# Chunks of 12, 12, 16 and 24, three row blocks side by side at the start, and products taken more pairs behind the casts

### What is the reference?

```
# x [8192,128], adj [8192,8192], W1 [128,16], W2 [16,128,128], b [16,128], all float32
node = x @ W1                                  # [8192,16]
hw   = einsum('nc,kcf->nkf', x, W2)
mix  = einsum('nk,nkf->nf', node, hw)          # [8192,128]
y    = x + relu(adj @ mix + node @ b)
out  = (y - mean(y)) / sqrt(var(y) + 1e-5)     # over the last axis
```

### What does the change do?

Chunks become 12, 12, 16 and 24 tiles. In the first chunk the pairs of row blocks 0, 1 and 2 are taken side by side, one pair of columns for all three blocks in turn, so 18 pairs use the first 12 tiles in the order in which they are made; then block 3 follows alone, as before. The loops count half pairs. The lead ahead of pair 0 is 14 steps, the next 24 steps come every 1.5 half pairs (a tile in 1.5 pairs), the others every 6 half pairs (a tile in 6 pairs). Products are taken 3 half pairs behind at first, rising by one for every 8 half pairs up to 14. The scaled products have three buffers in place of two, xT two in place of three. At the start W1 and the first x columns come in one DMA, ScalarE makes all four high parts of W2, GpSimd two and VectorE two of the low parts, and VectorE splits the first two halves of x. The second half's node product has a bank of its own.

```
-CHUNKS = (8, 16, 16, 24)
+CHUNKS = (12, 12, 16, 24)
-XS = 3
+XS = 2
-LEAD = 22
-EARLY = 54
-BEHIND = 7
-AHEAD = 1
-WARM = 8
+LEAD = 14
+EARLY = LEAD + 2 * CHUNKS[0]
+BEHIND = 14
+WARM = 7
+SB = 3
+AHEAD = 2
...
+    where = [(0, blk, 2 * n) for n in range(CHUNKS[0] // 2) for blk in range(ACCS)]
     for c, size in enumerate(CHUNKS):
-        for blk in range(NB):
-            first.append(len(where))
+        for blk in range(0 if c else ACCS, NB):
             where += [(c, blk, base[c] + 2 * n) for n in range(size // 2)]
...
     def pos(j):
         if j < EARLY:
-            return 2 * (j - LEAD)
-        return 2 * (EARLY - LEAD) + 13 * (j - EARLY) // 4
+            return 3 * (j - LEAD) // 2
+        return 3 * (EARLY - LEAD) // 2 + 6 * (j - EARLY)
+    def pos_d(j):
+        return pos(j) + (1 if j < EARLY else 2)
     def taken(j):
-        return pos(j) + min(BEHIND, 3 + max(0, pos(j) + 6) // 24)
+        return pos(j) + min(BEHIND, 3 + max(0, pos(j)) // 8)
...
+    def mix_at(tile):
+        return burst_at(tile) + (4 if 2 * tile < EARLY else 6)
...
-        scaled = sb("scaled", [P, 2, KA, F])
+        scaled = sb("scaled", [P, SB, KA, F])
...
-        node_ps = bank[7]
+        node_bank = [bank[7], bank[1]]
...
             def scale_bank(tile, q):
-                if q == 0 and tile >= 2:
-                    act.wait_ge(folded, 2 * (tile - 1))
+                if q == 0 and tile >= SB:
+                    act.wait_ge(folded, 2 * (tile - SB + 1))
...
             def mix_step(j):
-                if j == 1:
-                    hi_of_half(1)
+                if j == 3:
                     hi_of_node(0)
+                if j in (5, 7):
+                    hi_part((j - 5) // 2)
...
-            act.dma_start(w1_sb, W1.rearrange("c (i s k) -> c i s k", s=2, k=K)).then_inc(w1_in, 16)
-            act.dma_start(b_sb, b).then_inc(b_in, 16)
-            act.wait_ge(w1_in, 16)
+            act.wait_ge(first_in, 16)
             nc.scalar.copy(w1_hl[:], w1_sb).then_inc(w1_hi_done, 1)
-            hi_of_half(0)
-            for q in range(2):
+            for q in range(4):
                 act.wait_ge(w2_in[q], 16)
                 w = slice(KB * q, KB * (q + 1))
                 nc.scalar.copy(w2_hi[:, w], w2_sb[:, w]).then_inc(w2_hi_done, 1)
...
+            nc.vector.tensor_copy(xT_hi[:, 0], x0_sb).then_inc(x_hi_dve, 1)
...
-            for x in range(START, PAIRS + 3):
-                if 0 <= x < PAIRS:
-                    u += x == first[u + 1]
-                    if x < PAIRS - SPLIT:
-                        pair(x, u)
-                if x in step_at:
-                    step_a(step_at[x])
-                if x - 1 in step_at:
-                    step_d(step_at[x - 1])
+            for t in range(START, 2 * (PAIRS + 3)):
+                if t % 2 == 0 and 0 <= t < 2 * (PAIRS - SPLIT):
+                    pair(t // 2)
+                if t in step_d_at:
+                    step_d(step_d_at[t])
+                if t in step_at:
+                    step_a(step_at[t])
```

More of the change, by code:

```diff
@@ L99, in graph_norm_kernel @@
     START = pos(0)
-    assert len(taken_at) == STEPS
+    assert len(taken_at) == len(step_d_at) == STEPS and len(mix_of) == TILES
     def drain_at(u):
[L103 to L106, removed]
+        for t in range(2 * done[u] + 8, 2 * done[u] + 16):
+            if t in burst_of and u >= NB:
+                return t
+        return 2 * done[u] + (6 if u < ACCS else 10)
     drain_of = {drain_at(u): u for u in range(UNITS)}
@@ L122, in bias_unit @@
     def bias_unit(h):
-        return next(u for u in range(h, UNITS, NB) if first[u] >= pos(8 * h - 4) + 4)
+        return next(u for u in range(h, UNITS, NB) if 2 * begin[u] + 4 >= pos(8 * h - 4) + 8)
     bias_at = {bias_unit(h): h for h in range(HALVES)}
     bias_order = sorted(bias_at)
-    node_of = {max(5, 8 * h - 5): h for h in range(1, HALVES)}
+    bias_pair = {begin[u] + 2: u for u in bias_at}
+    node_of = {8 * h - 5: h for h in range(1, HALVES)}
     def bias_count(h):
@@ L171, in graph_norm_kernel @@
         ones = mix_raw[:, 0]
-        zeros = sb("zeros", [P, ROWS], BF16)
+        zeros = part[:, 0].rearrange("p n f -> p (n f)").bitcast(BF16)
         eps_sb = sb("eps_sb", [P, 1])
@@ L247, in wait_drained, with wait_x_hi, wait_w2_lo @@
                 engine.wait_ge(drained, u - NB + 1)
-        def wait_x_lo(engine, tiles):
[L251 to L255, removed]
+        def wait_x_hi(engine, tiles):
+            if tiles <= 2 * HT:
+                engine.wait_ge(x_hi_dve, (tiles + HT - 1) // HT)
+            else:
+                engine.wait_ge(xT_hi_done, tiles - 2 * HT)
+        def wait_x_lo(engine, tiles):
+            if tiles <= 2 * HT:
+                engine.wait_ge(x_lo_dve, (tiles + HT - 1) // HT)
+            else:
+                engine.wait_ge(xT_lo_done, tiles - 2 * HT)
+        def wait_w2_lo(engine, q):
             if q < 2:
-                engine.wait_ge(w2_hi_done, q + 1)
+                engine.wait_ge(w2_lo_pool, q + 1)
             else:
-                engine.wait_ge(w2_hi_dve, q - 1)
+                engine.wait_ge(w2_lo_done, q - 1)
         def rows_of(half):
@@ L304, in _ @@
                              ).then_inc(w2_in[q], 16)
-            for h in range(1, XS):
-                load_x(h)
+            load_x(1)
+            sp.dma_start(b_sb, b).then_inc(b_in, 16)
+            load_x(2)
             for i in range(AR):
+                if i == 2:
+                    load_x(3)
                 load_adj(i)
-            halves, rows = XS, 0
+            halves, rows = XS + 2, 0
             for i in range(AR, QUADS):
                 x = 2 * (i - AR) + 2
-                while halves < HALVES and x >= burst_at(HT * halves - 18) + 3:
+                while halves < HALVES and 2 * x >= burst_at(HT * halves - 14) + 6:
                     load_x(halves)
                     halves += 1
-                if rows < NB and x >= first[LAST + rows - 1] + 10:
+                if rows < NB and x >= begin[LAST + rows - 1] + 10:
                     load_rows(rows)
@@ L360, in lo_of_mix @@
                                         ALU.subtract).then_inc(mix_lo_done, 1)
-            pool.wait_ge(ident_set, 1)
+            for q in range(2):
+                w = slice(KB * q, KB * (q + 1))
+                pool.wait_ge(w2_hi_done, q + 1)
+                nc.gpsimd.tensor_tensor(w2_lo[:, w], w2_sb[:, w], w2_hi[:, w], ALU.subtract).then_inc(w2_lo_pool, 1)
+            pool.wait_ge(b_in, 16)
+            nc.gpsimd.tensor_copy(b_hl[:], b_sb).then_inc(b_hi_done, 1)
             pool.wait_ge(b_hi_done, 1)
@@ L448, in hi_part, with mix_step @@
                                ).then_inc(hi_done, 1)
+            def mix_step(j):
+                if j < 2 * TILES:
+                    scale_bank(j // 2, j % 2)
+                if j == 3:
+                    hi_of_node(0)
+                if j in (5, 7):
+                    hi_part((j - 5) // 2)
+                if j in x_split_at:
+                    hi_of_x(x_split_at[j])
+                if j - 2 in node_of:
+                    hi_of_node(node_of[j - 2])
             def copy_out(u):
-                if u >= w2_home:
-                    act.wait_ge(w2_lo_done, 4)
+                if u >= first_home - 1:
+                    wait_w2_lo(act, 1)
+                    wait_w2_lo(act, 3)
+                    wait_x_lo(act, HT)
                     act.wait_ge(w1_lo_done, 1)
                     act.wait_ge(b_lo_done, 2)
-                act.wait_ge(used, first[u + 1])
+                act.wait_ge(used, done[u])
                 nc.scalar.copy(acc_sb[:, u], acc[u % ACCS][:]).then_inc(copied, 1)
@@ L497, in _ @@
                 nc.scalar.copy(w2_hi[:, w], w2_sb[:, w]).then_inc(w2_hi_done, 1)
[L498 to L515, removed]
+            ends = {2 * done[LAST + e]: e for e in range(NB)}
+            for t in range(START, 2 * (PAIRS + 16)):
+                if t % 2 == 0 and AHEAD <= t // 2 < PAIRS:
+                    hi_part(t // 2)
+                if t in taken_at:
+                    mix_step(taken_at[t])
+                if t in mix_of:
+                    hi_of_mix(mix_of[t])
+                if t in drain_of and drain_of[t] < NB:
+                    copy_out(drain_of[t])
+                if t - 22 in ends and ends[t - 22] < END:
+                    deviation(ends[t - 22])
+                if t - 26 in ends and ends[t - 26] < END:
+                    normalise(ends[t - 26])
+                if t - 30 in ends and ends[t - 30] < END:
+                    store(ends[t - 30])
             for half in range(2):
@@ L599, in drain @@
                 c, blk = divmod(u, NB)
-                dve.wait_ge(used, first[u + 1] - (SPLIT if u == UNITS - 1 else 0))
+                dve.wait_ge(used, done[u] - (SPLIT if u == UNITS - 1 else 0))
                 wait_drained(dve, u - NB)
@@ L677, in normalise @@
```

(126 more changed lines are left out.)

92 lines of the change are left out of this document (38 added, 54 removed).

### Where does the old version spend its time?

The page is one execution under the profiler, slowest core; times in us unless marked ns, Lnnn a source line. Parts: engine busy times, 40 slices in busy tenths (PEclk is TensorE's granted clock), DMA queues, the critical chain, the costliest instruction groups (busy, mean ns, idle before and its releaser), DMA issues.

```text
span 913.1 us, 13053 instructions
## 1 busy us (share of the span) xinstructions
PE 900.3 (99%) x3983; PEld 737.9 (81%) x3983; DVE 859.4 (94%) x1424; ACT 726.4 (80%) x1263; POOL 278.5 (30%) x258
## 2 busy tenths in 40 slices
PE   7999999999999999999999999999999999999997
PEld 4788888888888888888888888888888888888886
DVE  7999999999999999999999999889999999999997
ACT  6788888887877777778777777777788788788785
POOL 5754465464324426244346242222000000000000
PEclk9999999999999999999999999999999999999999
DMA  8067767687877777787877777878999999999992
GB/s 339 24 243 258 290 256 277 260 317 277 322 289 301 295 291 294 289 309 282 296 284 303 285 308 280 319 276 334 392 394 387 411 403 402 402 407 402 407 399 95
DMA packets 44997, 283.05 MB, mean 310 GB/s; under 512 B 4992, under 2 KB 5632, under 8 KB 12160
## 3 DMA queue, kind: packets, MB, share of 16 engines
q1 hardware_dynamic: 42192, 277.96, 78.6%
q10 hardware_dynamic: 2736, 4.26, 1.2%
HBM read 278.00 MB, written 4.19 MB: 309 GB/s over the span
## 4 chain that ended last, share of the span: by engine, by line
PE 94%; DVE 2%; ACT 2%; issue 1%; POOL 1%; DMA 0%; DVEq 0%; ACTq 0%; POOLq 0%
PE bank L816 25%; PE bank L811 25%; PE bank L813 25%; PE bank L776 6%; PE bank L781 6%; PE bank L786 6%; PE bank L868 1%; DVE part L580 1%; PE bank L750 1%; ACT scaled L417 1%; ACT hi_ring L447 0%; PE bank L856 0%; DMA acc_sb<-W 0%; DVE lo_ring L530 0%; DVE parts L548 0%
## 5 line engine op out<-in xcount | busy, mean ns | idle before, releaser
L530 DVE TENSOR_TENSOR lo_ring<-a_ring,hi_ring 128x1024 fp32r<-128x1024 f32 x512 | 611.6, 1234 | 35.1 <-ACT hi_ring L447 34.4
L447 ACT CAST hi_ring<-a_ring 128x1024 fp32r<-128x1024 f32 x511 | 530.0, 1059 | 114.2 <-PE bank L816 113.4
L811 PE MATMUL bank<-hi_ring,mix_lo 128*128 128x512 f32 x1018 | 397.5, 390 | 0.0
L813 PE MATMUL bank<-hi_ring,mix_hi 128*128 128x512 f32 x1018 | 396.2, 389 | 0.0
L816 PE MATMUL bank<-lo_ring,mix_hi 128*128 128x512 f32 x1018 | 313.6, 389 | 0.1
L816 PEld LDWEIGHTS bank<-lo_ring,mix_hi 128*128 128x128 f32 x1018 | 191.0, 188 | 40.5 <-DVE lo_ring L530 0.6
L811 PEld LDWEIGHTS bank<-hi_ring,mix_lo 128*128 128x128 f32 x1018 | 191.1, 188 | 39.2
L813 PEld LDWEIGHTS bank<-hi_ring,mix_hi 128*128 128x128 f32 x1018 | 191.1, 188 | 39.2
L349 POOL TENSOR_TENSOR scaled<-scaled 128x512 f32<-128x512 f32 x64 | 83.4, 1304 | 334.7 <-DVE lo_ring L530 332.8
L417 ACT ACTIVATE scaled<-bank,node 128x128 f32<-128x128 f32 x512 | 146.0, 372 | 25.9 <-POOL folded_sum L354 12.7
L776 PE MATMUL bank<-w_hi,xT_hi 128*128 128x512 f32 x256 | 101.1, 395 | 5.7 <-ACT scaled L417 3.3
(11 more groups left out here) (58 smaller groups left out, 283.6 us busy)
## 6 DMA issues: line engine op xcount, KB each, us to landing
a_ring<-adj SPq DMA_DIRECT2D x256, 1024.0 KB, 5.2
xT<-x_cols SPq DMA_DIRECT2D x16, 256.0 KB, 5.0
x_blk<-x_rows SPq DMA_DIRECT2D x16, 256.0 KB, 5.4
out<-o_sb ACTq DMA_DIRECT2D x15, 256.0 KB, 7.5
acc_sb<-W SPq DMA_DIRECT2D x4, 256.0 KB, 4.1
out<-o_sb ACTq DMA_DIRECT2D x1, 128.0 KB, 1.7
acc_sb<-W ACTq DMA_DIRECT2D x1, 64.0 KB, 3.1
acc_sb<-b ACTq DMA_DIRECT2D x1, 64.0 KB, 3.5
```

Source lines behind the costliest of these rows:

```text
L447: nc.scalar.copy(hi_ring[:, x % RING], a_ring[:, i % AR, 2 * (x % 2):2 * (x % 2) + 2]).then_inc(hi_done, 1)
L530: nc.vector.tensor_tensor(lo_ring[:, x % RING], a_ring[:, i % AR, 2 * (x % 2):2 * (x % 2) + 2], hi_ring[:, x % RING], ALU.subtract).then_i ...
L811: nc.tensor.matmul(sums, mix_lo[:, slot(t + n)], hi_ring[:, s, n], start=(x == first[u] and n == 0), stop=False)
L813: nc.tensor.matmul(sums, mix_hi[:, slot(t + n)], hi_ring[:, s, n], start=False, stop=False)
```

### What were the times without the change?

| | before |
|---|---|
| median of 3 runs | 915.25 us |
| profiled execution, own time | 914.87 us |
| its span | 913.1 us |
| TensorE busy | 900.3 us (99%) |
| VectorE busy | 859.4 us (94%) |
| ScalarE busy | 726.4 us (80%) |
| GpSimd busy | 278.5 us (30%) |
| mean granted TensorE clock | 0.996 |
| DMA moved | 283.05 MB, mean 310 GB/s |
| chain that ended last | TensorE 94%, VectorE 2%, ScalarE 2% |

### What was predicted before the run?

TensorE's own stream, full from 40 us on, was taken to bound the kernel. From 915.25 us, minus 3.0 (earlier pairs) plus 1.2 (packing) gave 913.45, and another 0.7 (buffer, start) gave 912.7 us; range 908.8 to 916.8.

### What happened to the run time?

The kernel needs nearly the same time, 0.22% less.

The kernel after takes 912.92 us (median of 14 runs, 912.43 to 914.76) against 914.83 us before (14 runs beside it): a ratio of 0.9978, 95% interval 0.9971 to 0.9986, 1.9 us faster.

A forecast was written before the change was run, and what follows sets the result against it.

The forecast's parts named there:

- TensorE's stream bounds the kernel, and time can only come from the head: Whole kernel: TensorE full from 40 us, main matmuls unchanged; of the first 40 us, 12.9 us are lost.
- step 5: Dense phase, a tile every 1.5 pairs: VectorE 4.84 us a tile against TensorE's 4.74, costing 1.2 us over 12 tiles.
- Starting the pairs after 7 tiles in place of 11: Head, 10 to 40 us: 4/11 of the 8.3 us lost there, 3.0 us saved.
- The rest of the head: Head: third scaled buffer and reordered start may give another 0.7 us of 5.6 us waited there.
- The third buffer of scaled products acts on the lead: Head: the third scaled buffer, counted with the reordered start, may give 0.7 us of the waits there.
- The sum by engine: Dense phase, work per tile: TensorE 4.74 us, VectorE 4.84, ScalarE 4.61; VectorE leads by 0.1 us, before any jitter.
- The row that VectorE's load was taken from: Profile row, 40 to 60 us before the change: VectorE busy 19.27 of 20 us at 4 pairs a tile.
- The strongest way to slower: Dense phase: in-order bursts and casts wait on each other, clock falls, about 918.5 us; slower by over 0.2% given 0.20.

### Why was the prediction right, and which of its terms were not?

The main cause of the measured outcome: TensorE's stream has fewer holes at the start, since the pairs begin behind 78 useful matmuls (all but the warming ones on zeros) in place of 128, and VectorE no longer splits pair 0 into its high and low part ahead of its first combine. In the first 40 us TensorE issues 127 useful matmuls in place of 105, 22 at 0.2257 us or 5.0 us. The packed phase, in which a tile of products goes into every 1.5 pairs, gives part of it back: from 40 to 100 us 10 matmuls fewer or 2.3 us, from 100 to 200 us two fewer; from 200 us on both kernels run alike. That leaves about 2 us; 1.9 us were measured.

1. *TensorE's stream bounds the kernel, and time can only come from the head.* Right as to where it can be gained: 3111 matmuls before and 3110 after between 200 and 900 us. It can be lost behind the head too, as step 5 shows.

2. *Starting the pairs after 7 tiles in place of 11 saves 3.0 us.* Right in kind: with only the long lead put back the kernel took 915.51 us, 2.6 us more. The size came out near partly by luck. It took 4/11 of the losses between 10 and 40 us, as if they were spread evenly; in the kernel before, the 50 matmuls that the short lead leaves out ahead of pair 0 took 13.39 us for 11.28 us of stream, 2.1 us lost, and most of the rest was lost ahead of them.

3. *The rest of the head, the third scaled buffer and the reordered start, may give 0.7 us.* This step failed. The first 78 useful matmuls were over 3.8 us sooner (28.19 us in place of 31.99), and about half of it has a reason that the prediction doesn't name: VectorE no longer splits pair 0 ahead of its first combine. With that split put back into the new kernel, TensorE stood 2.08 us, the granted clock fell to 0.86 between 10 and 20 us, pair 0 started 1.85 us late, and the time was 914.98 us: 2.1 us more, as much as the whole change gains. The 0.43 us spacing of matmuls in such a slice is the lower of the two clock levels, 1.2 GHz; at 2.4 GHz they stand 0.23 us apart. In the kernel before, three stalls of 1.0 us or more and one of 0.78 us came ahead of the same fall (0.83 between 20 and 30 us); its eight matmuls at the lower level are some 1.6 us of the 3.8 in that execution (an estimate: 0.2 us each). Taking the split out of the old kernel alone brought its 79th useful matmul 1.3 us sooner and kept the clock at 1.00 there, yet made the whole 1.6 us slower (916.32 us): no other engine cast the first pair in the lead, and from 40 to 100 us TensorE issued 253 matmuls in place of 264. The gain needs ScalarE's early casts as well. The new division of the splits of W2 and x is worth about half a us at most (913.45 us with the old one put back), which is not clear of the noise.

4. *The third buffer of scaled products acts on the lead.* It doesn't. With two buffers pair 0 starts at 27.96 us, no later than the 28.19 us with three, but in the packed phase ScalarE waits 7.1 us on GpSimd's folds in place of 0.3, and the time is 915.33 us: 2.4 us more.

5. *Packing a tile into 1.5 pairs costs 1.2 us, because VectorE needs 0.1 us a tile more than TensorE.* Too small by a factor of three: from pair 0 to 100 us TensorE fell 4.1 us behind its stream, against 0.5 us in the kernel before, so the packed phase cost about 3.6 us; its waits on VectorE's part sums there come to 2.6 us. The cause was partly right. Moving VectorE's node transposes behind the combine, with no work removed, gained nothing (913.22 us), which speaks for load and against this order; leaving out three of four such transposes in four places, some 4 us of VectorE's work, gained about 1.0 us (911.95 us) and left a new wait of 1.4 us on GpSimd. The sum by engine charged VectorE's excess alone and named no other wait; with VectorE relieved, TensorE waited for the next engine. The row that VectorE's load was taken from, 40 to 60 us, holds 5.4 us ahead of pair 0, but this did no harm: from 60 to 100 us VectorE was busy 38.58 of 40 us, nearly the same share.

6. *The strongest way to slower: in-order bursts and casts wait on each other, 918.5 us.* It didn't happen in the kernel as changed, but it lies next to it. With one cast of ScalarE two half pairs earlier the kernel took 928.22 us, ScalarE stood 18.9 us on VectorE's sums, and the granted clock fell to 0.94 from 40 to 100 us. The place in the order at which results are taken, behind the casts, is what keeps the packed phase from this. The Trainium skill states the rule in "PSUM — Partial Sum Buffer", section "Engine vs sequencer instructions": the queues of ScalarE, VectorE and GpSimd are strictly first in, first out. The trace agrees: the casts of pairs behind the waiting mix cast did not pass it, and VectorE waited 10.6 us for them.

So that 912.7 us came close to 912.92 us is luck, by errors of opposite sign: the rest of the start was given 0.7 us and won 3.8, the short lead was given 3.0 us and won 2.1, and the packed phase was charged 1.2 us and cost 3.6. Each of three parts (short lead, VectorE free of pair 0, third buffer), taken away alone, brings the kernel back to 915.0 to 915.5 us. Their losses add up to 7.1 us, far more than the 1.9 us of the whole, so they are not shares of the gain: the packed schedule pays only with all three. Where the rest of the 3.8 us comes from (beyond the 1.85 us by which the split delays pair 0) stays open: two buffers or the old division of the splits, put back alone, leave pair 0 at 27.96 and 28.22 us, and the earlier transposes of the second half's node and the order of steps were not run alone.

### What carries over to other kernels?

When the bounding engine has holes only in the fill phase, count its useful instructions over the same work before and after, not only its busy time: this separates a shorter fill from a faster one. In a fill phase look first for work that no one needs yet and that stands in program order ahead of the first link of the chain; give it to an engine with room there, and check that both inputs of the freed instruction come in time. In a phase where three engines are within some per cent of full, the place where an in-order engine takes a result can matter more than its load: here two half pairs were worth 15 us, and 4 us less load was worth about 1 us.

### What did the runs show of the hardware?

The split of pair 0 cost more than its kind elsewhere: the subtraction took 2.20 us at 12.56 us in the kernel before, and 1.65 us where it was put back, against a mean of 1.234 us over all 512. GpSimd's folds ran at the same time, and the first two of them were longer too. GpSimd's timeline of the kernel before, then of that kernel with the split moved into the loop:

```profile
11.93 1.75 POOL L349 TENSOR_TENSOR scaled<-scaled 128x512 f32<-128x512 f32 x1
13.75 1.60 POOL L354 TENSOR_TENSOR folded_sum<-scaled 128x256 f32<-128x256 f32 x1
```

```profile
12.50 1.29 POOL L349 TENSOR_TENSOR scaled<-scaled 128x512 f32<-128x512 f32 x1
13.86 0.73 POOL L354 TENSOR_TENSOR folded_sum<-scaled 128x256 f32<-128x256 f32 x1
```

With the split gone from beside them, both fell to their means (1.30 and 0.75 us), and the sum was ready at 14.59 us in place of 15.35 although it was begun later. So in these executions the early split held up VectorE's own combine and GpSimd's fold ahead of it. The Trainium skill, "SBUF — State Buffer", section "Who interferes with whom", says that a VectorE instruction with two SBUF inputs contends with a GpSimd instruction that reads SBUF. The rows of both engines agree with that; that the ports are the reason, no run here shows.

With the split put back into the new kernel, a stall of TensorE of 2.08 us was followed by matmuls 0.43 us apart in place of 0.23 for about 3 us (17.29 to 20.41 us): eight of them at 0.2 us more, some 1.6 us on top of the stall (an estimate). By the means, the fall is not in every execution. Of 58 executions of the kernel before that ran beside the experiments, 21 had a mean granted clock of 0.997 or less, with a median of 915.33 us, and 37 had 0.998 or more, with 914.66 us; all 14 of the kernel after had 0.998 or more. Executions with the lower mean are thus some 0.7 us longer, and the greater part of the gain does not hang on it.
